# Layer 2 of a four-layer model: the w3 product in three f16 passes, and a part of the local attention's tail on GpSimd

## The chip, the cores and the metric

The kernel runs on one core of a Trainium2 chip. The metric is the device time of one execution in microseconds (us); lower is better. TensorE (PE, with its weight loads shown as PEld), VectorE (DVE), ScalarE (ACT), GpSimd (POOL) and SyncE (SP) each run a program of their own and meet only at semaphores.

## The reference, cut to what matters

Four layers follow each other on 4096 tokens of 128 features. Each is `x = x + attention(norm(x)) + ffn(norm(x))`. The change lies in layer 2 alone: an attention over the last three tokens, and a feed-forward net of five products with 512 hidden features.

```python
def _L2_attn_ref(x, Wq, bq, Wk, bk, Wv, bv, Wo, bo):
    ...
    q = (x @ Wq.T + bq).reshape(B, T, H, d).transpose(0, 2, 1, 3)
    ...
    scores = jnp.stack([jnp.einsum('bhtd,bhtd->bht', q, _shift(k, j)) * scale for j in range(WINDOW)], axis=-1)
    ...
    att = jax.nn.softmax(scores, axis=-1)
    y = sum((att[..., j:j + 1] * _shift(v, j) for j in range(WINDOW)))
    y = y.transpose(0, 2, 1, 3).reshape(B, T, C)
    return y @ Wo.T + bo

def _L2_ffn_ref(x, w1_w, w1_s, w2_w, w2_s, h1_w, h1_s, h2_w, h2_s, w3_w, w3_s):
    ...
    h = jax.nn.silu(_tlin(x, w1_w, w1_s)) * _tlin(x, w2_w, w2_s)
    h = jax.nn.gelu(_tlin(h, h1_w, h1_s), approximate=False)
    h = jax.nn.gelu(_tlin(h, h2_w, h2_s), approximate=False)
    return _tlin(h, w3_w, w3_s)
```

## The kernel before

Layer 2 treats the tokens in eight chunks of 512 (`NCH` = 8, `CHUNK` = 512, each `TPC` = 4 tiles of 128). Every engine runs the same list of steps for each chunk, in an order written by hand; `Fori` loops hold the first six chunks in pairs and two more are written out. A chunk on PE is: the products with Wq, Wk, Wv and with w1, w2 (`from_x`); the 16 products of `h1` and, in their middle, the sums over heads (`head_sums`) and the transposes of the next chunk's normalized tokens; the 16 products of `h2`; the products with `w3` (L2094); and the products of the attention's result `y` with Wo (L2098), into the same bank `OUT_B`. All but the last two and the transposes are made in three f16 passes: hi times hi, hi times lo, lo times hi (L2029 to L2031), where `hi` is the value in f16 and `lo` what is left of it. For each `w3` product PE waits for `g2_done`, the Gelu of hidden tile `kt` that ACT writes in f32 into `h3` (L2161). Each f32 matmul stands in the trace as two records.

The tail of the attention on DVE comes at the end of a chunk. ACT takes the exponentials of the three scores in one instruction (L2157, `e`). DVE adds them (L2237, L2238), takes the reciprocal (L2239, `rden`), multiplies each with the values shifted by 0, 1 and 2 tokens (L2241), adds the three (L2242, L2243), multiplies by `rden` into `y` (L2245) and signals `y_ready`. Each step waits for the one ahead of it (`link`, semaphore `tail_step`). When PE has finished the chunk (`d_mm`), DVE adds bank `OUT_B` to `x` (L2251).

GpSimd in this layer multiplies w3 by its scale once (L2010) and adds the output bias to each chunk of `x` when that chunk has been normalized (L2015, x8).

Of the kernel before, what the change touches and what calls it, by code (L numbers as in the profile page):

```python
# [7 lines left out]
F16 = mybir.dt.float16  # L8
I32 = mybir.dt.int32
ALU = mybir.AluOpType  # L10
ACT = mybir.ActivationFunctionType
AX = mybir.AxisListType

P = 128
BATCH, SEQ, DM = 16, 256, 128
TILES = BATCH * SEQ // P
CHUNK = 512
NCH = BATCH * SEQ // CHUNK
TPC = CHUNK // P
# [12 lines left out]
def sl(i, n):  # L32

    return bass.ds(i, n)
# [1879 lines left out]
KT2 = HID2 // P  # L1914
WIN = 3
# [53 lines left out]
def layer2(k, norm, before, kk, v, st):  # L1969
# [3 lines left out]
    nc, w, xh, xl = k.nc, k.w, norm.xh, norm.xl  # L1973
    prep, scaled = k.sem("l2_prep"), k.sem("l2_w3_and_bias")
    q_mm, copied, pj_ready, s_mm = k.sem("w_qkv"), k.sem("w_copied"), k.sem("w_pj"), k.sem("w_s")
    m_cp, mx_step, d_ready, e_ready = k.sem("w_m"), k.sem("w_mx"), k.sem("w_d"), k.sem("w_e")
    pj_hi_done, pj_lo_done = k.sem("w_pj_hi"), k.sem("w_pj_lo")
    tail_step, y_ready = k.sem("w_tail"), k.sem("w_y")
# [3 lines left out]
    c_mm, g2_done, d_mm, x_added = k.sem("f2_c"), k.sem("f2_g2"), k.sem("f2_d"), k.sem("f2_x")  # L1982
    OUT_B, W_B = 4, (5, 6, 7)
    scale = 1.0 / float(HD) ** 0.5
    MXS, TLS = 2, 10
    h1, h2, h3 = (k.sb(f"f2_h{n}", [P, KT2, CHUNK], ctx=st) for n in (1, 2, 3))
    h1_hi, h1_lo, h2_hi, h2_lo = (k.sb(f"f2_h{n}_{part}", [P, KT2, CHUNK], F16, ctx=st)
                                  for n in (1, 2) for part in ("hi", "lo"))
    sg = k.sb("f2_sg_sb", [P, 2, CHUNK], ctx=st)
# [5 lines left out]
    e = k.sb("w_e_sb", [P, WIN, 2, SEQ], ctx=st)  # L1995
# [7 lines left out]
    def shifted(a, j):  # L2003
        return a[:, :, WIN - 1 - j:WIN - 1 - j + SEQ]

    def pool_program(pool):
        pool.memset(kk[:, :, 0:WIN - 1], 0.0).then_inc(prep, 1)
        pool.memset(v[:, :, 0:WIN - 1], 0.0).then_inc(prep, 1)

        pool.tensor_tensor(w["w3"][:], w["w3"][:], w["s3"][:].unsqueeze(1).to_broadcast([P, KT2, DM]),  # L2010
                           ALU.mult).then_inc(scaled, 1)
        for c in range(NCH):
            pool.wait_ge(norm.z_ready, c * TPC + TPC)
            xc = k.x[:, c * TPC:c * TPC + TPC, :]
            pool.tensor_tensor(xc, xc, w["a2bo"][:].unsqueeze(1).to_broadcast([P, TPC, DM]),  # L2015
                               ALU.add).then_inc(scaled, 1)

    def pe_program(pe):
        pe.sem_inc(s_mm, 3)
        pe.sem_inc(b_mm, 4)  # L2020
        pe.sem_inc(c_mm, 4)
        pe.sem_inc(d_mm, 1)
        pe.wait_ge(before.parts_made, 1 + len(L2_SPLIT))
        def chunk(i, m, last):
            at = sl(i * CHUNK, CHUNK)

            def product(bank, hi, lo, x_hi, x_lo, first, last):

                pe.matmul(k.ps[:, bank, :], hi, x_hi, start=first, stop=False)  # L2029
                pe.matmul(k.ps[:, bank, :], hi, x_lo, start=False, stop=False)  # L2030
                return pe.matmul(k.ps[:, bank, :], lo, x_hi, start=False, stop=last)  # L2031

            def from_x(bank, name, t):
                hi, lo = (part[name][:, t * P:t * P + P] for part in (k.w_hi, k.w_lo))
                return product(bank, hi, lo, xh[:, at], xl[:, at], True, True)

            def hidden(name, h_hi, h_lo, t, kt):
                hi, lo = (part[name][:, kt, t * P:t * P + P] for part in (k.w_hi, k.w_lo))
                return product(t, hi, lo, h_hi[:, kt, :], h_lo[:, kt, :], kt == 0, kt == KT2 - 1)

            def gate_up(t):
                if t < 2:
                    pe.wait_ge(g2_done, i * 4 + 4)
                else:
                    pe.wait_ge(h_ready, 2 + i * 4 + t - 1)
                from_x(t % 2, "w1", t).then_inc(a_mm, 1)
                from_x(2 + t % 2, "w2", t).then_inc(a_mm, 1)

            pe.wait_ge(norm.lo_done, i + 1)
            pe.wait_ge(d_ready, i + 1)  # L2050
            from_x(W_B[0], "a2q", 0).then_inc(q_mm, 1)
            pe.wait_ge(before.added, 2 + NCH)
            from_x(W_B[1], "a2k", 0).then_inc(q_mm, 1)
            gate_up(0)
            gate_up(1)
            from_x(W_B[2], "a2v", 0).then_inc(q_mm, 1)
            gate_up(2)
            gate_up(3)

            def head_sums():  # L2060
                pe.wait_ge(copied, i * 3 + 3)
                for j in range(WIN):
                    pe.wait_ge(pj_lo_done, i * 3 + j + 1)
                    pe.matmul(k.ps[:, W_B[j], :], k.heads16[:], pj_hi[:, j, :], start=True, stop=False)
                    pe.matmul(k.ps[:, W_B[j], :], k.heads16[:], pj_lo[:, j, :], start=False,
                              stop=True).then_inc(s_mm, 1)

            ORDER = [(t, kt) for t in (0, 1) for kt in range(KT2 - 1)] + [(0, KT2 - 1), (1, KT2 - 1)]
            ORDER += [(t, kt) for t in (2, 3) for kt in range(KT2)]
            for n, (t, kt) in enumerate(ORDER):  # L2070
                if n == 2 * KT2:
                    head_sums()
                    if not last:
                        pe.wait_ge(x_added, i + 1)
                        norm.turn(pe, i + 1, OUT_B, 1 - m)
                if kt == 0 and t < 2:
                    pe.wait_ge(h_ready, 2 + i * 4 + 3 + t)
                pe.wait_ge(lo1_done, i * 4 + kt + 1)
                ins = hidden("h1", h1_hi, h1_lo, t, kt)
                if kt == KT2 - 1:  # L2080
                    ins.then_inc(b_mm, 1)
            for t, kt in ORDER:
                pe.wait_ge(lo2_done, i * 4 + max(t, kt) + 1)
                ins = hidden("h2", h2_hi, h2_lo, t, kt)
                if kt == KT2 - 1:
                    ins.then_inc(c_mm, 1)
            pe.wait_ge(scaled, 1)
            pe.wait_ge(x_added, i + 1)
            if not last:
                pe.wait_ge(norm.lo_done, i + 2)  # L2090
            for kt in range(KT2):
                pe.wait_ge(g2_done, 4 + i * 4 + kt + 1)
                for t in range(TPC):
                    pe.matmul(k.ps[:, OUT_B, t * P:t * P + P], h3[:, kt, t * P:t * P + P], w["w3"][:, kt, :],  # L2094
                              start=(kt == 0 and t == 0), stop=False, skip_group_check=True)
            pe.wait_ge(y_ready, 1 + i + 1)
            for t in range(TPC):
                ins = pe.matmul(k.ps[:, OUT_B, t * P:t * P + P], y[:, t * P:t * P + P], w["a2o"][:],  # L2098
                                start=False, stop=True, skip_group_check=True)
            ins.then_inc(d_mm, 1)  # L2100

        with pe.Fori(0, NCH // 2 - 1) as pair:
            for m in range(2):
                chunk(pair * 2 + m, m, False)
        for m in range(2):
            chunk(NCH - 2 + m, m, m == 1)

    def act_program(act):
        act.sem_inc(g2_done, 4)
        act.wait_ge(prep, 2)  # L2110
        def chunk(i, m, last):
# [38 lines left out]
            for t in range(KT2):  # L2150
# [4 lines left out]
                               scale=w["hs1"][:, t:t + 1]).then_inc(hi2_done, 1)  # L2155
            act.wait_ge(d_ready, 1 + i + 1)
            act.activation(e[:], e[:], ACT.Exp, scale=scale).then_inc(e_ready, 1)  # L2157
            for t in range(KT2):
                act.wait_ge(c_mm, 4 + i * 4 + t + 1)
                act.wait_ge(d_mm, i + 1)  # L2160
                act.activation(h3[:, t, :], k.ps[:, t, :], ACT.Gelu, scale=w["hs2"][:, t:t + 1]).then_inc(g2_done, 1)  # L2161

        with act.Fori(0, NCH // 2 - 1) as pair:
# [5 lines left out]
    def dve_program(dve):  # L2169
# [6 lines left out]
        def chunk(i, m, last):  # L2176
            n = 0

            def link(ins):

                nonlocal n
                n += 1
                ins.then_inc(tail_step, 1)
                dve.wait_ge(tail_step, i * TLS + n)
# [11 lines left out]
            def low_part2(t):  # L2196
                dve.wait_ge(g1_done, i * 4 + t + 1)
                dve.wait_ge(hi2_done, i * 4 + t + 1)
                dve.tensor_tensor(h2_lo[:, t, :], h2[:, t, :], h2_hi[:, t, :], ALU.subtract).then_inc(lo2_done, 1)

            dve.wait_ge(b_mm, i * 4 + 4)
            gated(0)
            gated(1)
# [33 lines left out]
            link(dve.tensor_tensor(den[:], e[:, 0], e[:, 1], ALU.add))  # L2237
            link(dve.tensor_tensor(den[:], den[:], e[:, 2], ALU.add))  # L2238
            link(dve.reciprocal(rden[:], den[:]))  # L2239
            for j in range(WIN):  # L2240
                link(dve.tensor_tensor(e[:, j], e[:, j], shifted(v, j), ALU.mult))  # L2241
            link(dve.tensor_tensor(e[:, 0], e[:, 0], e[:, 1], ALU.add))  # L2242
            link(dve.tensor_tensor(e[:, 0], e[:, 0], e[:, 2], ALU.add))  # L2243
            dve.wait_ge(d_mm, i + 1)
            link(dve.tensor_tensor(y[:].rearrange("p (b t) -> p b t", b=2), e[:, 0], rden[:], ALU.mult))  # L2245
            dve.sem_inc(y_ready, 1)
            assert n == TLS
            dve.wait_ge(d_mm, 1 + i + 1)
            dve.wait_ge(scaled, 1 + i + 1)
            xs = k.x[:, sl(i * TPC, TPC), :]  # L2250
# [404 lines left out]
def layer1(k, l2):  # L2655
# [33 lines left out]
    with ExitStack() as st:  # L2689
        gated = ffn1(k, chunk, attention, last_weights, norm, st)  # L2690
    second = layer2(k, norm, gated, kk, v, l2)
    with k.nc.Block() as block:

# [150 lines left out]
```

## Time and profile before

| | |
|---|---|
| median of 3 runs | 1121.0 us (1120.88 to 1124.98) |
| the profiled execution's own time | 1122.84 us |
| its span | 1121.3 us |
| busy: PE, DVE, ACT, POOL | 89%, 69%, 57%, 36% |
| granted TensorE clock, mean | 0.945 of full speed |

A timeline row gives start and duration in us, engine, line, operation, output and inputs, how many were merged, and in square brackets how long the engine was idle ahead of it and what ended that. Durations of neighbouring instructions on one engine may overlap a little, since the next one starts while the last one drains. Layer 2 takes some 285 us of the span, from about 557 us to 842 us.

### The profile page before, as it was taken

Reading aid. Unit: us, or ns where it says so; the run is one execution under the profiler, and the core shown is the slowest. Engines: PE = TensorE matmul, PEld = TensorE weight load, DVE = VectorE, ACT = ScalarE, POOL = GpSimd, SP = SyncE. Lnnn points to the kernel's source line nnn. Section 1 sums busy time; section 2 is a strip of 40 time slices with the busy share of each in tenths; the row PEclk is TensorE's granted clock in tenths of the full one; section 3 lists DMA queues with packets and bytes.
Section 4 is the critical chain, followed back from the end, with each engine's and each line's share of the span. In section 5 each row is a group of like instructions: output and inputs, shape, how many; then the busy total and the mean of one; then the engine's idle time right before and its main releaser. Section 6 shows DMA issues by size and latency. Waiting matters only on the chain. (4 is left out here: it accounts for less than half of the span.)

```text
span 1121.3 us, 30553 instructions
## 1 busy us (share of the span) xinstructions
PE 994.9 (89%) x10716; PEld 593.4 (53%) x10717; DVE 774.1 (69%) x1399; ACT 642.9 (57%) x1148; POOL 398.3 (36%) x563
## 2 busy tenths in 40 slices
PE   5389599999859999989899999999998699999895
PEld 2256488895534555546645555455555355555442
DVE  9754145543788799936677778777777788997345
ACT  3722144442537677763476576766755377777564
POOL 2154577775055455546000000000000555555111
PEclk9689599999979899999999999999998699999998
DMA  9578854542663233352000000000007533332002
GB/s 279 211 233 261 283 142 133 174 138 79 205 221 88 86 113 108 90 163 76 1 1 2 0 0 0 0 0 0 1 1 239 176 92 109 108 108 76 1 1 76
DMA packets 166618, 114.27 MB, mean 102 GB/s; under 512 B 15732, under 2 KB 160382, under 8 KB 166546
## 3 DMA queue, kind: packets, MB, share of 16 engines
q1 hardware_dynamic: 161938, 104.40, 30.9%
q0 software_dynamic: 4608, 8.93, 2.3%
q8 instruction: 42, 0.69, 0.3%
q14 instruction: 30, 0.25, 0.1%
HBM read 77.04 MB, written 37.29 MB: 102 GB/s over the span
## 5 line engine op out<-in xcount | busy, mean ns | idle before, releaser
L1628 ACT ACTIVATE at_p<-banks 128x512 f32<-128x512 f32 x384 | 222.9, 597 | 88.7 <-PE banks L1497 84.8
L1643 DVE TENSOR_REDUCE at_mx<-banks 128x12 f32<-128x1536 f32 x128 | 224.1, 1758 | 31.1 <-PE banks L1482 29.2
L1433 POOL TENSOR_SCALAR_AFFINE_SELECT at_p<-at_p 128x512 f32<-128x512 f32 x256 | 160.1, 637 | 141.5 <-ACT at_p L1628 135.2
L1497 PE MATMUL banks<-at_qbl,at_kst 128*128 128x512 f16 x384 | 144.9, 395 | 1.5 <-ACT at_p L1628 1.5
L2029 PE MATMUL banks<-f_h_hi,w_hi_h 128*128 128x512 f16 x256 | 97.3, 380 | 4.8 <-DVE f_h_lo L2194 2.7
L2015 POOL TENSOR_TENSOR x_res<-x_res,w_a2bo 128x512 f32<-128x512 f32 x8 | 10.2, 1277 | 254.0 <-DVE ln_z L1948 254.0
L2030 PE MATMUL banks<-f_h_lo,w_hi_h 128*128 128x512 f16 x256 | 97.0, 379 | 0.0
L2031 PE MATMUL banks<-f_h_hi,w_lo_h 128*128 128x512 f16 x256 | 97.0, 379 | 0.0
L422 POOL DMA_INDIRECT expert_rows<-xn_tok,slot x64 | 65.9, 1029 | 82.0 <-DVE slot L976 42.3
L1005 DVE TENSOR_TENSOR ex_h_sb<-ex_sg,banks 128x512 f32<-128x512 f32 x56 | 38.2, 687 | 69.3 <-ACT ex_sg L503 45.2
L1510 PE MATMUL banks<-at_p,at_va 128*32 128x256 f32 x1024 | 82.4, 383 | 0.0
L1497 PEld LDWEIGHTS banks<-at_qbl,at_kst 128*128 128x128 f16 x384 | 36.3, 97 | 64.4 <-ACT at_p L1628 52.5
L1475 PE MATMUL banks<-at_ksc,at_qst 32*128 32x128 f16 (+1 forms) x1024 | 46.4, 257 | 22.0 <-DVE at_mx L1643 10.7
L662 PE MATMUL banks<-w_Wd,ex_h_sb 128*128 (+1 forms) x448 | 59.0, 288 | 6.9 <-DVE ex_h_sb L1005 6.9
L503 ACT ACTIVATE ex_sg<-banks 128x512 f32<-128x512 f32 x56 | 33.6, 603 | 51.8 <-PE banks L745 30.5
L1508 PE MATMUL banks<-at_p,at_va 128*32 128x128 f32 x1024 | 57.7, 288 | 2.9 <-POOL at_p L1433 2.9
L662 PEld LDWEIGHTS banks<-w_Wd,ex_h_sb 128*128 128x128 f32 x448 | 55.4, 202 | 9.1 <-DVE ex_h_sb L1005 7.1
L433 POOL DMA_INDIRECT expert_outs<-ex_x_lo,rows_back_to x48 | 48.0, 1001 | 16.5 <-issue 16.5
L1425 POOL COPY at_va<-v_all 128x128 f32 (+1 forms) x64 | 16.9, 295 | 87.9 <-ACT v_all L1237 87.6
L2029 PEld LDWEIGHTS banks<-f_h_hi,w_hi_h 128*128 128x128 f16 x256 | 25.0, 98 | 43.4 <-DVE f_h_lo L2194 13.0
L1508 PEld LDWEIGHTS banks<-at_p,at_va 128*32 128x32 f32 x1024 | 23.0, 108 | 42.7 <-issue 37.0
L1475 PEld LDWEIGHTS banks<-at_ksc,at_qst 32*128 32x128 f16 x1024 | 15.8, 93 | 54.6 <-DVE at_mx L1643 37.0
(421 smaller groups left out, 2365.3 us busy)
## 6 DMA issues: line engine op xcount, KB each, us to landing
xnT<-kernel_padded SPq DMA_DIRECT2D x8, 1024.0 KB
at_qst<-at_q_stacked SPq DMA_DIRECT2D x32, 256.0 KB, 3.0
at_ksc<-at_k_stacked SPq DMA_DIRECT2D x32, 256.0 KB, 3.3
at_kst<-at_k_stacked SPq DMA_DIRECT2D x32, 256.0 KB, 2.8
at_qbl<-at_q_stacked SPq DMA_DIRECT2D x128, 64.0 KB, 1.9
expert_rows<-ex_h_sb SPq DMA_DIRECT2D x1, 5760.0 KB, 18.0
gate_up_then_rows<-expert_rows SPq DMA_DIRECT2D x20, 260.0 KB, 3.4
ssm_powers<-kernel_padded SPq DMA_DIRECT2D x4, 1024.0 KB, 6.4
```

What stands on the lines that cost most here:

```text
L422: pool.indirect_dma_start(rows_in, bass.IndirectOffsetOnAxis(ap=slot[:, n, t:t + 1], axis=0), z[:, t, :], None).then_inc(rows_sent[quarter ...
L662: ins = pe.matmul(k.ps[:, OB[m], t * P:t * P + P], h[:, m, it, t * P:t * P + P], wd[:, sl(at, DM)], start=(it == 0), stop=(it == IT - 1), ...
L1433: pool.affine_select(out=blk, in_=blk, compare_op=ALU.is_ge, fill=0.0, base=0, pattern=[[0, 4], [1, P]], channel_multiplier=-1).then_inc(p ...
L1475: pe.matmul(k.ps[:, banks.start + j, at:at + keys], qst[m][rows, g, at:at + P], ksc[m][rows, g, 0:keys], start=(at == 0), stop=False, skip ...
L1497: pe.matmul(o, kst[m][:, g, kt * P:kt * P + P], qbl[m][:, g, :, qt * P:qt * P + P], start=True, stop=True).then_inc(t_mm, 1)
L1508: pe.matmul(o[:, P:SEQ], va[m][:, 1, 4 * g + j, :], p1[:, g, j, :], start=(g % 2 == 0), stop=False, skip_group_check=True)
L1510: ins = pe.matmul(o, va[m][:, 0, 4 * g + j, :], p0[:, g, j, :], start=False, stop=(g % 2 == 1), skip_group_check=True)
L1628: act.activation(dst, k.ps[:, turn_bank(old, g * 3 + n), :].rearrange("p (j q) -> p j q", j=4), ACT.Exp, scale=scale).then_inc(p_ready, 1)
L1643: dve.tensor_reduce(mx[:, batch[1], :, g * 4:g * 4 + 4].rearrange("p n j -> p j n"), k.ps[:, score_banks(batch, g), 0:3 * P].rearrange("p ...
L2029: pe.matmul(k.ps[:, bank, :], hi, x_hi, start=first, stop=False)
L2030: pe.matmul(k.ps[:, bank, :], hi, x_lo, start=False, stop=False)
L2031: return pe.matmul(k.ps[:, bank, :], lo, x_hi, start=False, stop=last)
```

## The change

The products with w3 are split in high and low parts as the other ones are. GpSimd makes `w3_hi` and `w3_lo` once; ACT applies Gelu to each tile twice, first into f16 (`h3_hi`), then into f32 (`h3`, which now lies in `xnT`); DVE subtracts (`low_part3`) into `h3_lo`; PE makes three f16 passes. The three products of the exponentials with the values and the two additions leave DVE for GpSimd (`weighted_values`), which signals each on `ev_done`. Three of DVE's four `low_part3` stand between the reciprocal and `y`, the fourth behind `y`.

```diff
@@ -1982,8 +1982,12 @@
     c_mm, g2_done, d_mm, x_added = k.sem("f2_c"), k.sem("f2_g2"), k.sem("f2_d"), k.sem("f2_x")
     OUT_B, W_B = 4, (5, 6, 7)
     scale = 1.0 / float(HD) ** 0.5
-    MXS, TLS = 2, 10
-    h1, h2, h3 = (k.sb(f"f2_h{n}", [P, KT2, CHUNK], ctx=st) for n in (1, 2, 3))
+    MXS, TLS, EVS = 2, 5, 5
+    h1, h2 = (k.sb(f"f2_h{n}", [P, KT2, CHUNK], ctx=st) for n in (1, 2))
+    h3 = k.xT[:, 0:KT2 * CHUNK].rearrange("p (t n) -> p t n", t=KT2)
+    w3_hi, w3_lo = (k.sb(f"w_{part}_w3", [P, KT2, DM], F16, ctx=st) for part in ("hi", "lo"))
+    h3_hi, h3_lo = (k.sb(f"f2_h3_{part}", [P, KT2, CHUNK], F16, ctx=st) for part in ("hi", "lo"))
+    hi3_done, lo3_done, ev_done = k.sem("f2_h3_hi"), k.sem("f2_h3_lo"), k.sem("w_ev")
     h1_hi, h1_lo, h2_hi, h2_lo = (k.sb(f"f2_h{n}_{part}", [P, KT2, CHUNK], F16, ctx=st)
                                   for n in (1, 2) for part in ("hi", "lo"))
     sg = k.sb("f2_sg_sb", [P, 2, CHUNK], ctx=st)
@@ -2008,12 +2012,33 @@
         pool.memset(v[:, :, 0:WIN - 1], 0.0).then_inc(prep, 1)
 
         pool.tensor_tensor(w["w3"][:], w["w3"][:], w["s3"][:].unsqueeze(1).to_broadcast([P, KT2, DM]),
-                           ALU.mult).then_inc(scaled, 1)
-        for c in range(NCH):
+                           ALU.mult).then_inc(prep, 1)
+        def add_bias(c):
             pool.wait_ge(norm.z_ready, c * TPC + TPC)
             xc = k.x[:, c * TPC:c * TPC + TPC, :]
             pool.tensor_tensor(xc, xc, w["a2bo"][:].unsqueeze(1).to_broadcast([P, TPC, DM]),
                                ALU.add).then_inc(scaled, 1)
+
+        add_bias(0)
+        pool.wait_ge(prep, 3)
+        pool.wait_ge(before.added, 2 + NCH)
+        pool.tensor_copy(w3_hi[:], w["w3"][:]).then_inc(prep, 1)
+        pool.wait_ge(prep, 4)
+        pool.tensor_tensor(w3_lo[:], w["w3"][:], w3_hi[:], ALU.subtract).then_inc(scaled, 1)
+
+        def weighted_values(c):
+            pool.wait_ge(copied, c * 3 + 3)
+            pool.wait_ge(tail_step, c * TLS + 3)
+            for j in range(WIN):
+                pool.tensor_tensor(e[:, j], e[:, j], shifted(v, j), ALU.mult).then_inc(ev_done, 1)
+            for j in (1, 2):
+                pool.wait_ge(ev_done, c * EVS + 2 + j)
+                pool.tensor_tensor(e[:, 0], e[:, 0], e[:, j], ALU.add).then_inc(ev_done, 1)
+
+        for c in range(NCH):
+            if c + 1 < NCH:
+                add_bias(c + 1)
+            weighted_values(c)
 
     def pe_program(pe):
         pe.sem_inc(s_mm, 3)
@@ -2084,15 +2109,21 @@
                 ins = hidden("h2", h2_hi, h2_lo, t, kt)
                 if kt == KT2 - 1:
                     ins.then_inc(c_mm, 1)
-            pe.wait_ge(scaled, 1)
+            pe.wait_ge(scaled, 2)
             pe.wait_ge(x_added, i + 1)
             if not last:
                 pe.wait_ge(norm.lo_done, i + 2)
             for kt in range(KT2):
-                pe.wait_ge(g2_done, 4 + i * 4 + kt + 1)
+                pe.wait_ge(hi3_done, i * 4 + kt + 1)
                 for t in range(TPC):
-                    pe.matmul(k.ps[:, OUT_B, t * P:t * P + P], h3[:, kt, t * P:t * P + P], w["w3"][:, kt, :],
-                              start=(kt == 0 and t == 0), stop=False, skip_group_check=True)
+                    o, own = k.ps[:, OUT_B, t * P:t * P + P], slice(t * P, t * P + P)
+                    pe.matmul(o, h3_hi[:, kt, own], w3_hi[:, kt, :], start=(kt == 0 and t == 0), stop=False,
+                              skip_group_check=True)
+                    pe.matmul(o, h3_hi[:, kt, own], w3_lo[:, kt, :], start=False, stop=False, skip_group_check=True)
+                pe.wait_ge(lo3_done, i * 4 + kt + 1)
+                for t in range(TPC):
+                    pe.matmul(k.ps[:, OUT_B, t * P:t * P + P], h3_lo[:, kt, t * P:t * P + P], w3_hi[:, kt, :],
+                              start=False, stop=False, skip_group_check=True)
             pe.wait_ge(y_ready, 1 + i + 1)
             for t in range(TPC):
                 ins = pe.matmul(k.ps[:, OUT_B, t * P:t * P + P], y[:, t * P:t * P + P], w["a2o"][:],
@@ -2158,6 +2189,7 @@
             for t in range(KT2):
                 act.wait_ge(c_mm, 4 + i * 4 + t + 1)
                 act.wait_ge(d_mm, i + 1)
+                act.activation(h3_hi[:, t, :], k.ps[:, t, :], ACT.Gelu, scale=w["hs2"][:, t:t + 1]).then_inc(hi3_done, 1)
                 act.activation(h3[:, t, :], k.ps[:, t, :], ACT.Gelu, scale=w["hs2"][:, t:t + 1]).then_inc(g2_done, 1)
 
         with act.Fori(0, NCH // 2 - 1) as pair:
@@ -2197,6 +2229,11 @@
                 dve.wait_ge(g1_done, i * 4 + t + 1)
                 dve.wait_ge(hi2_done, i * 4 + t + 1)
                 dve.tensor_tensor(h2_lo[:, t, :], h2[:, t, :], h2_hi[:, t, :], ALU.subtract).then_inc(lo2_done, 1)
+
+            def low_part3(t):
+                dve.wait_ge(g2_done, 4 + i * 4 + t + 1)
+                dve.wait_ge(hi3_done, i * 4 + t + 1)
+                dve.tensor_tensor(h3_lo[:, t, :], h3[:, t, :], h3_hi[:, t, :], ALU.subtract).then_inc(lo3_done, 1)
 
             dve.wait_ge(b_mm, i * 4 + 4)
             gated(0)
@@ -2237,14 +2274,14 @@
             link(dve.tensor_tensor(den[:], e[:, 0], e[:, 1], ALU.add))
             link(dve.tensor_tensor(den[:], den[:], e[:, 2], ALU.add))
             link(dve.reciprocal(rden[:], den[:]))
-            for j in range(WIN):
-                link(dve.tensor_tensor(e[:, j], e[:, j], shifted(v, j), ALU.mult))
-            link(dve.tensor_tensor(e[:, 0], e[:, 0], e[:, 1], ALU.add))
-            link(dve.tensor_tensor(e[:, 0], e[:, 0], e[:, 2], ALU.add))
+            for t in range(KT2 - 1):
+                low_part3(t)
+            dve.wait_ge(ev_done, i * EVS + EVS)
             dve.wait_ge(d_mm, i + 1)
             link(dve.tensor_tensor(y[:].rearrange("p (b t) -> p b t", b=2), e[:, 0], rden[:], ALU.mult))
             dve.sem_inc(y_ready, 1)
             assert n == TLS
+            low_part3(KT2 - 1)
             dve.wait_ge(d_mm, 1 + i + 1)
             dve.wait_ge(scaled, 1 + i + 1)
             xs = k.x[:, sl(i * TPC, TPC), :]
```

DVE, the end of a chunk written out (`w_e_sb` are the exponentials, `w_den` and `w_rden` their sum and its reciprocal, `f_h_lo` the low parts). Before:

```order
L2238 TENSOR_TENSOR w_den<-w_den,w_e_sb 128x512
L2239 RECIPROCAL w_rden<-w_den 128x512
L2241 TENSOR_TENSOR w_e_sb<-w_e_sb,w_v_sb 128x512 x3
L2242 TENSOR_TENSOR w_e_sb<-w_e_sb 128x512
L2243 TENSOR_TENSOR w_e_sb<-w_e_sb 128x512
L2245 TENSOR_TENSOR w_y_sb<-w_e_sb,w_rden 128x512
L2251 TENSOR_TENSOR x_res<-x_res,banks 128x512
```

The same place in the changed kernel:

```order
L2275 TENSOR_TENSOR w_den<-w_den,w_e_sb 128x512
L2276 RECIPROCAL w_rden<-w_den 128x512
L2236 TENSOR_TENSOR f_h_lo<-xnT,f_h_hi 128x512 x3
L2281 TENSOR_TENSOR w_y_sb<-w_e_sb,w_rden 128x512
L2236 TENSOR_TENSOR f_h_lo<-xnT,f_h_hi 128x512
L2288 TENSOR_TENSOR x_res<-x_res,banks 128x512
```

Five operations have left DVE's tail and four subtractions have come in, one of them between `y` and the addition to `x`.

GpSimd, the start of layer 2 (`w_w` is w3 here, `w_hi_w` and `w_lo_w` its parts). Before:

```order
L1804 TENSOR_TENSOR w_lo_h<-w_h,w_hi_h 128x2048
L2007 MEMSET w_k_sb 128x2x2
L2008 MEMSET w_v_sb 128x2x2
L2010 TENSOR_TENSOR w_w<-w_w,w_s 128x512
L2015 TENSOR_TENSOR x_res<-x_res,w_a2bo 128x512 x8
L2692 UNCONDITIONAL_BRANCH
```

In the changed kernel:

```order
L2012 MEMSET w_v_sb 128x2x2
L2014 TENSOR_TENSOR w_w<-w_w,w_s 128x512
L2019 TENSOR_TENSOR x_res<-x_res,w_a2bo 128x512
L2025 CAST w_hi_w<-w_w 128x512
L2027 TENSOR_TENSOR w_lo_w<-w_w,w_hi_w 128x512
L2019 TENSOR_TENSOR x_res<-x_res,w_a2bo 128x512
L2033 TENSOR_TENSOR w_e_sb<-w_e_sb,w_v_sb 128x512 x3
L2036 TENSOR_TENSOR w_e_sb<-w_e_sb 128x512 x2
```

The bias of the next chunk is added ahead of a chunk's five new operations, and the two last rows are those five, once per chunk.

On PE the 16 f32 products with w3 become 48 in f16, eight of the high part and four of the low part (L2125) for each hidden tile in turn, and the last four of them need the last low part.

## Rows read from the trace of the kernel before

**Rows 1.** Busy time of PE, PEld, DVE, ACT, POOL; then PE's clock.

```profile
560.00:600.00 40.00, 39.30 (x201) 19.86 (x199) 29.71 (x48) 26.85 (x40) 1.27 (x1) 1.00 0.00 1
```

**Rows 2.** Timeline of PE: chunk 1's end, and the first and last chunk's w3.

```profile
588.55 3.73 PE L2094 MATMUL banks<-w_w,f_h 128*128 128x128 f32 x32
...
624.00 3.73 PE L2094 MATMUL banks<-w_w,f_h 128*128 128x128 f32 x32
627.58 1.06 PE L2098 MATMUL banks<-w_a2o,w_y_sb 128*128 128x128 f32 x8
628.47 0.38 PE L2029 MATMUL banks<-f_x_hi,w_hi_a2q 128*128 x1
...
835.71 3.73 PE L2094 MATMUL banks<-w_w,f_h 128*128 128x128 f32 x32
```

**Rows 3.** Timeline of DVE, chunk 1: the normalizing, and the tail.

```profile
606.63 1.11 DVE L1948 TENSOR_SCALAR ln_z<-x_res,ln_mv,ln_rstd 128x128 f32 x4
...
618.93 0.69 DVE L2238 TENSOR_TENSOR w_den<-w_den,w_e_sb 128x512 f32<-128x512 f32 x1
619.65 3.35 DVE L2239 RECIPROCAL w_rden<-w_den 128x512 f32<-128x512 f32 x1
623.04 2.14 DVE L2241 TENSOR_TENSOR w_e_sb<-w_e_sb,w_v_sb 128x512 f32<-128x512 f32 x3
...
626.67 0.69 DVE L2245 TENSOR_TENSOR w_y_sb<-w_e_sb,w_rden 128x512 f32<-128x512 f32 x1
```

**Rows 4.** Timeline of ACT at the same place.

```profile
621.62 0.69 ACT L2161 ACTIVATE f_h<-banks,w_hs 128x512 f32<-128x512 f32 x1 [1.01 <-PE banks L2031]
624.21 0.69 ACT L2161 ACTIVATE f_h<-banks,w_hs 128x512 f32<-128x512 f32 x1 [1.90 <-PE banks L2031]
624.91 1.28 ACT L2127 ACT_TABLE_LOAD   x1
```

**Rows 5.** Timeline of PE in layer 0: f16 matmuls of 128 columns.

```profile
149.80 0.22 PE L744 MATMUL banks<-ex_x_hi,w_hi_g 128*128 128x128 f16 x1
149.86 0.22 PE L745 MATMUL banks<-ex_x_hi,w_lo_g 128*128 128x128 f16 x1
149.91 0.22 PE L743 MATMUL banks<-ex_x_hi,w_hi_g 128*128 128x128 f16 x1
```

**Rows 6.** Timeline of POOL: adding the bias in chunk 1.

```profile
607.82 1.27 POOL L2015 TENSOR_TENSOR x_res<-x_res,w_a2bo 128x512 f32<-128x512 f32 x1 [34.19 <-DVE ln_z L1948]
```

**Rows 7.** Timeline of POOL, layer 1: two-input operations, and casts between.

```profile
503.93 0.61 POOL L1802 CAST w_hi_w<-w_w 128x512 f16<-128x512 f32 x1
504.62 1.15 POOL L1804 TENSOR_TENSOR w_lo_w<-w_w,w_hi_w 128x512 f16<-128x512 f32 x1
505.72 1.07 POOL L1802 CAST w_hi_w<-w_w 128x512 f16<-128x512 f32 x1
```

**Rows 8.** Timeline of DVE in the same microseconds, and a like one undisturbed.

```profile
504.70 1.62 DVE L1865 TENSOR_TENSOR at_hi_sb<-xnT,at_hi_sb 128x512 f16<-128x512 f16 x1
506.30 0.69 DVE L1874 TENSOR_TENSOR f_h_sb<-f_sg,banks 128x512 f32<-128x512 f32 x1
...
525.92 0.68 DVE L1865 TENSOR_TENSOR at_hi_sb<-xnT,at_hi_sb 128x512 f16<-128x512 f16 x1
```

**Rows 9.** DVE's tiny operation L1692: ns least/median/most.

```profile
L1692 DVE TENSOR_TENSOR at_mx<-at_mx x32: 175/377/2464, 324.3 to 1028.2; 128x16 f32<-128x16 f32 x32
```

**Rows 10.** Groups of DVE: reciprocals from a bank and from SBUF.

```profile
L1658 DVE RECIPROCAL at_rden<-banks 128x32 f32<-128x32 f32 x32 | 11.2, 349 | 5.4 <-PE banks L1532 5.4
...
L913 DVE RECIPROCAL gate_inv<-gate_red 128x32 f32<-128x32 f32 x1 | 0.4, 353 | 0.0
```

**Rows 11.** Busy time by engine where PE had gaps, and its clock.

```profile
260.00:264.00 4.00, 2.71 (x37) 2.54 (x36) 0.69 (x1) 1.63 (x5) 2.28 (x3) 1.00 0.12 37
...
1052.00:1056.00 4.00, 3.58 (x16) 1.37 (x14) 0.38 (x1) 2.41 (x6) 0.00 (x0) 1.00 0.00 0
1056.00:1060.00 4.00, 3.17 (x14) 1.78 (x15) 1.00 (x6) 1.12 (x3) 0.00 (x0) 0.83 0.01 2
1060.00:1064.00 4.00, 4.00 (x8) 1.71 (x7) 3.90 (x7) 2.01 (x3) 0.00 (x0) 0.74 0.01 2
```

## The prediction

> **What bounds the kernel now.** I read the busy time by stretch first. In layer 2 PE is busy for 39.30 of 40 us at the full clock, 2.4 GHz, while DVE has 29.71, ACT 26.85 and POOL 1.27 [rows 1]. So PE's own list sets the pace there, and what another engine is given costs nothing until PE waits for it. Next I read PE's timeline at a chunk's end. The w3 products start at 588.55 in chunk 0 and at 835.71 in chunk 7, seven chunks later, so a chunk takes 35.31 us [rows 2]. In chunk 1 w3 runs from 624.00 to 627.58 (3.58 us), the products with Wo follow at once, and the next chunk's first matmul starts at 628.47 (0.89 us later) [rows 2]. Then the same microseconds on DVE: the sum of the exponentials is ready at 618.93 + 0.69 = 619.62, the reciprocal ends at 623.00, and `y` ends at 626.67 + 0.69 = 627.36 [rows 3]. PE asks for `y` at 627.58. **The tail of the attention has 0.22 us of slack**: PE is the bound, and DVE is right behind it. This is the number to keep.
>
> The profiled execution took 1122.84 us with a span of 1121.3, and the median of the runs is 1121.0; the change in layer 2 is worked out in the span and added to the median.
>
> **The change part by part.**
>
> *PE.* 16 f32 matmuls that take 3.58 us are removed [rows 2]. 48 f16 matmuls of 128 columns come in. Layer 0 has this form at the full clock; starts are 149.80, 149.86, 149.91, so 0.055 to 0.06 us each, 0.056 taken [rows 5]. 48 x 0.056 = 2.69 us: PE alone would gain 0.89 us a chunk, 7.1 us in all.
>
> The Trainium skill says otherwise (TensorE: Matmul & The Clock Gate, Back-to-back issue gap): a stream of pairs of weight load and matmul runs at about 81 ns each at 128 columns. By that page the 48 would take some 3.9 us, more than the f32 form, and there would be no gain on PE at all. The trace's rows have the same pairs at 0.056 us and disagree with it.
>
> *ACT.* Four more Gelu of some 0.7 us a chunk. The last f32 Gelu now starts at 624.21 after waiting 1.90 us for PE, and the table load behind it ends at 626.19 [rows 4]. With the f16 one ahead of each, the last high part is there at about 624.9 and the last f32 one by about 625.6. PE comes to the last high part after three tiles of 12 matmuls, 624.00 + 2.02 = 626.0. ACT has the next product to wait for only past 628.47. The cover is ACT's idle time: no cost; without it 0.7 us each.
>
> *GpSimd, once.* The cast and subtraction of w3 are some 0.6 and 1.15 us [rows 7] at the start of the layer, and the first w3 product stands at 588.55 [rows 2], near the end of its chunk of 35 us: nothing.
>
> *GpSimd's new part.* One two-input operation on 128x512 in f32 takes 1.27 us [rows 6]; with f16 output 1.15, and its successor starts 0.05 before its recorded end [rows 7]. From DVE's normalizing (606.63 + 1.11) to GpSimd's start at 607.82 is a handover of 0.08 [rows 3, 6]; I take the same 0.08 from one GpSimd operation to one that depends on it, an estimate. The three products start at 619.70, each 1.22 after the last one, and end at 619.70 + 2.44 + 1.27 = 623.41. The two additions, if nothing disturbs them, end at 624.76 and 626.11. DVE's own five operations, which they replace, ended by 626.67, where `y` starts [rows 3], because they stood behind the reciprocal. So far this is even.
>
> *The two engines against each other.* Here lies the cost. A DVE subtraction with two SBUF inputs takes 0.68 us undisturbed, but at 504.70 one took 1.62 [rows 8]: a GpSimd operation had started at 504.62 and ended at 505.77 [rows 7], and the DVE one ended at 506.32, 0.55 later. The GpSimd cast behind it took 1.07 where its equal took 0.61 [rows 7], ending 0.47 after the DVE one. So they took turns, whole instructions at a time. A second place: L1692 has 16 columns, takes 175 ns at least, and 2464 at most, under GpSimd's long addition of layer 1 [rows 9]. DVE's operations on a bank, such as L1874 right behind, keep their 0.69 us [rows 8]. The four `low_part3` read `h3` and `h3_hi`, both in SBUF, and three stand exactly where GpSimd works.
>
> In chunk 1's time: the first low part is issued at 623.04, waits for the third product until 623.41 and ends 0.55 later, 623.96. The first addition, held up, ends 623.96 + 1.27 - 0.14 = 625.09 (0.14 of its start is overlapped: 0.61 - 0.47). The second low part ends at 625.64, the second addition at 626.77, the third low part at 627.32. Then `y`, 627.30 + 0.69 = 627.99, and the fourth low part, 628.70. PE needs it for its last four w3 matmuls: 628.70 + 0.07 handover + 4 x 0.056 + 0.89 for Wo = 629.88, against 628.47. That is **+1.41 us a chunk**. If DVE keeps its turn for all three low parts, the additions end at 626.33 and 627.67, `y` at 628.44, the fourth low part at 629.17, and PE at 630.35: +1.88. I take the middle, 1.65. The rest of the next chunk is paced from PE's start, so nothing makes it good: 8 x 1.65 = 13.2 us, 1121.0 + 13.2 = 1134.2; taken 1135.
>
> PE's gain is thus not lost but waits: it is idle for some 2.3 us in the tail, and the low parts, not its matmuls, end the stage.
>
> **The rivals.**
>
> *The clock falls in these gaps.* Between 624.00 and 629.88 PE would work 3.58 us, 61%. In layer 3 PE was busy 3.58 and 3.17 of 4 us with gaps between, and then the granted clock was 0.83 and 0.74 over 8 us [rows 11]: at its two levels (1.00 and 0.50) that is 1.36 + 2.08 = 3.4 us at 1.2 GHz, a loss of 1.7 us. Against it: 2.71 of 4 us in layer 0 left it at 1.00 [rows 11]. If it happens in four to eight chunks, 7 to 14 us more: 1142 to 1149.
>
> *GpSimd and DVE do not block each other here*, for example since the operands differ. Then the additions end at 626.11, `y` at 626.86, the fourth low part at 627.6, PE at 628.8: +0.3 a chunk, 1123. Rows 8 speak against it.
>
> *Faster*: the tail on GpSimd is quick enough to show PE's 0.89 us. PE breaks even if the last low part ends by 627.29, so the additions by 625.8. From 619.70 with two handovers that is five operations of at most 1.19 us with no blocking, and for the full gain 1.0 us, by which 1121.0 - 7.1 = 1113.9. The rows have 1.15 (with f16 output) and 1.27 [rows 6, 7]. It needs both conditions.
>
> *The reciprocal blocks GpSimd too.* Then GpSimd's chain starts at 623.0 and not 619.70, low parts of 0.55 come between, `y` ends at about 631.4 and PE at about 633.3: +4.8 a chunk, 1160. Against it: a reciprocal of 32 elements takes 349 ns from a bank and 353 from SBUF [rows 10], so it seems to use no second way into SBUF.
>
> For this rival the skill has the rule (SBUF — State Buffer, SBUF: two separate sides): the pair of ports that DVE and GpSimd share is an exclusive lock for a whole instruction, taken by DVE for two SBUF inputs or in a 2-port mode. The rows above show the first half of that; whether the long reciprocal counts as the second no row here shows directly.
>
> **How the numbers follow.** The forecast (turns taken, clock kept, 1132 to 1138) has 0.62; the same with falling clock 0.18; no blocking 0.08; faster 0.05; the reciprocal blocking 0.04; something slower that I don't see, 0.03. The range 1122 to 1150 takes in no blocking and nearly all of the clock case and leaves out some 0.12; the likeliest case's own range is 1131 to 1139. A measurement of this kernel can tell about 0.5% (5.6 us) from no change. Faster takes 0.05 and a little of its neighbour, 0.06; same takes no blocking and small outcomes of the forecast, 0.12; slower 0.82.
>
> **What would show it.** In the changed kernel's profile PE should wait before L2125 (the low-part matmuls) for DVE's L2236, most before the last one, and a chunk should take 36.7 to 37.2 us in place of 35.31. The `low_part3` between reciprocal and `y` should be recorded with 0.9 to 1.7 us and not 0.69, and GpSimd's two additions with 1.6 to 1.9. The matmuls L2120 and L2122 should stand 0.056 us apart while nothing waits. The three products on GpSimd should start under the reciprocal and keep 1.27 us; if they take over 3 us, the reciprocal blocks. A granted clock under 1.00 between 560 and 850 us would show the first rival. The prediction is wrong if low parts keep 0.69 us while GpSimd works, or if PE shows no wait there.

## The result, and the profile after

The changed kernel takes 1132.31 us in the median of 8 runs (1129.26 to 1136.5), the kernel before 1121.14 us beside it (8 runs). The ratio is 1.011, with a 95% interval of 1.0088 to 1.0132: slower by 1.1%, or 12.3 us. The forecast was 1135 with a range of 1122 to 1150. Among the runs of this document three single executions were far slower than the rest of their kernel (1197.45 us with h3 in its bank, 2410.11 with the order changed as well, 5247.74 of the kernel before); the ratios leave them out, the medians do not.

The chunk is the place to look. The operation that makes `y` stands in the trace once per chunk; here are count, ns least/median/most, and first and last start. Before:

```profile
L2245 DVE TENSOR_TENSOR w_y_sb<-w_e_sb,w_rden x8: 692/692/693, 591.2 to 838.3; 128x512 f32<-128x512 f32 x8
```

The same operation in the changed kernel:

```profile
L2281 DVE TENSOR_TENSOR w_y_sb<-w_e_sb,w_rden x8: 678/678/679, 588.3 to 846.2; 128x512 f32<-128x512 f32 x8
```

From first to last there are seven chunks: 247.1 / 7 = 35.30 us a chunk before and 257.9 / 7 = 36.84 after, 1.54 us more. Eight times that is 12.3 us, as much as the ratio says (by its interval, 9.9 to 14.8 us). The profiled executions themselves are 13.0 us apart. They differ outside the layer too: behind the last `y` lie 283.0 us before and 288.1 after, and 280.8 to 286.0 us in the six other kernels below, which are the same there.

The stretch of layer 2 that answers to [rows 1], columns as there:

```profile
560.00:600.00 40.00, 37.11 (x208) 17.91 (x206) 31.22 (x48) 28.55 (x44) 8.04 (x6) 1.00 0.00 1
```

PE has fallen from 39.30 to 37.11 busy us of 40: it waits now. The clock is still 1.00. The tail of chunk 1 on DVE, to be read against [rows 3]:

```profile
617.09 0.69 DVE L2275 TENSOR_TENSOR w_den<-w_den,w_e_sb 128x512 f32<-128x512 f32 x1
617.82 3.35 DVE L2276 RECIPROCAL w_rden<-w_den 128x512 f32<-128x512 f32 x1
621.36 4.04 DVE L2236 TENSOR_TENSOR f_h_lo<-xnT,f_h_hi 128x512 f16<-128x512 f32 x3 [0.19 <-DVE w_rden L2276]
625.33 0.68 DVE L2281 TENSOR_TENSOR w_y_sb<-w_e_sb,w_rden 128x512 f32<-128x512 f32 x1
626.30 0.69 DVE L2236 TENSOR_TENSOR f_h_lo<-xnT,f_h_hi 128x512 f16<-128x512 f32 x1 [0.29 <-DVE w_y_sb L2281]
```

And GpSimd in the same microseconds, the three products and the two additions:

```profile
617.92 3.46 POOL L2033 TENSOR_TENSOR w_e_sb<-w_e_sb,w_v_sb 128x512 f32<-128x512 f32 x3 [10.66 <-DVE w_den L2275]
621.46 3.39 POOL L2036 TENSOR_TENSOR w_e_sb<-w_e_sb 128x512 f32<-128x512 f32 x2
```

Three low parts of 0.69 us took 4.04 us together. They stand beside GpSimd's two additions, and those took 3.39 us. The three products ran under the reciprocal and took 3.46 us, undisturbed. The same two stretches cut finer, the first two low parts, the two additions and the third low part:

```profile
621.36 2.37 DVE L2236 TENSOR_TENSOR f_h_lo<-xnT,f_h_hi 128x512 f16<-128x512 f32 x2 [0.19 <-DVE w_rden L2276]
621.46 1.72 POOL L2036 TENSOR_TENSOR w_e_sb<-w_e_sb 128x512 f32<-128x512 f32 x1
623.26 1.60 POOL L2036 TENSOR_TENSOR w_e_sb<-w_e_sb 128x512 f32<-128x512 f32 x1
623.65 1.75 DVE L2236 TENSOR_TENSOR f_h_lo<-xnT,f_h_hi 128x512 f16<-128x512 f32 x1
```

The ends alternate: the first addition at 623.18, the second low part 0.55 later at 623.73, the second addition 1.13 later at 624.86, the third low part 0.54 later at 625.40. The first low part started ahead of the first addition and was not lengthened. PE's view of it, which answers to [rows 2]:

```profile
622.17 0.22 PE L2120 MATMUL banks<-w_hi_w,f_h_hi 128*128 128x128 f16 x1
622.22 0.22 PE L2122 MATMUL banks<-w_lo_w,f_h_hi 128*128 128x128 f16 x1
622.28 0.22 PE L2120 MATMUL banks<-w_hi_w,f_h_hi 128*128 128x128 f16 x1
...
623.79 0.40 PE L2125 MATMUL banks<-w_hi_w,f_h_lo 128*128 128x128 f16 x4 [0.34 <-DVE f_h_lo L2236]
...
625.46 0.40 PE L2125 MATMUL banks<-w_hi_w,f_h_lo 128*128 128x128 f16 x4 [0.83 <-DVE f_h_lo L2236]
...
627.05 0.40 PE L2125 MATMUL banks<-w_hi_w,f_h_lo 128*128 128x128 f16 x4 [0.74 <-DVE f_h_lo L2236]
627.28 1.11 PE L2129 MATMUL banks<-w_a2o,w_y_sb 128*128 128x128 f32 x8
628.23 0.38 PE L2054 MATMUL banks<-f_x_hi,w_hi_a2q 128*128 x1
```

The w3 stage starts at 622.17 and the next chunk at 628.23: 6.06 us, where it was 628.47 - 624.00 = 4.47 [rows 2]. Three of the four groups of low-part matmuls wait for DVE, the last with Wo behind it.

### The profile page after: what moved, and what is told of

Its sections match the earlier page's. It is cut to its first block and busy times, and to the rows that moved or that the text cites. A ratio compares the mean times of both kernels' runs of the same rounds, so it can differ in the third digit from the quotient of the medians.

```text
span 1134.3 us, 30901 instructions
## 1 busy us (share of the span) xinstructions
PE 989.5 (87%) x10844; PEld 584.3 (52%) x10845; DVE 786.1 (69%) x1391; ACT 660.4 (58%) x1180; POOL 452.5 (40%) x605
## 5 line engine op out<-in xcount | busy, mean ns | idle before, releaser
L2033 POOL TENSOR_TENSOR w_e_sb<-w_e_sb,w_v_sb 128x512 f32<-128x512 f32 x24 | 27.7, 1181 | 103.6 <-DVE w_den L2275 103.6
```

## Experiments

The theory to test: DVE operations with two operands in SBUF and GpSimd's operations on SBUF run one after the other, so the low parts and GpSimd's additions hold each other up, and the last low part ends the chunk. The rivals: GpSimd's own length; the f16 passes on PE; the mere place of the fourth low part; the clock. Each kernel is set against runs of the kernel before on the same chip.

**GpSimd's part alone.** From the changed kernel: w3's product, the Gelu and PE's waits as before, no low parts.

```diff
-            for t in range(KT2 - 1):
-                low_part3(t)
             dve.wait_ge(ev_done, i * EVS + EVS)
...
-            low_part3(KT2 - 1)
```

> GpSimd's part alone: w3 stays in f32, GpSimd makes the products with the values and their sums, DVE has no low parts of h3. If turn-taking between GpSimd and the low parts is the cost: GpSimd's additions keep 1.18 us, y is ready some 1 us before PE asks for it, a chunk takes 35.3 us and the time is that of before, 1121 (1118 to 1124). If GpSimd's own length were the cost, PE would wait for y here too and the time would be 1130 or more.

Measured: 1121.47 us against 1119.64, ratio 1.002 (0.9991 to 1.0048). The operation for `y`:

```profile
L2272 DVE TENSOR_TENSOR w_y_sb<-w_e_sb,w_rden x8: 692/693/693, 587.8 to 835.4; 128x512 f32<-128x512 f32 x8
```

247.6 / 7 = 35.37 us a chunk, as before the change. GpSimd's additions here, with ACT still writing the f32 Gelu into SBUF beside them:

```profile
L2036 POOL TENSOR_TENSOR w_e_sb<-w_e_sb x16: 1261/1266/1271, 585.2 to 834.1; 128x512 f32<-128x512 f32 x16
```

So GpSimd's length alone isn't the cost, ACT's writes do not lengthen the additions, and handing GpSimd the work gains nothing by itself either, since PE is the bound.

**The f16 passes alone.** DVE keeps the products and sums and has the low parts too.

```diff
-            weighted_values(c)
...
             for t in range(KT2 - 1):
                 low_part3(t)
-            dve.wait_ge(ev_done, i * EVS + EVS)
+            for j in range(WIN):
+                link(dve.tensor_tensor(e[:, j], e[:, j], shifted(v, j), ALU.mult))
+            link(dve.tensor_tensor(e[:, 0], e[:, 0], e[:, 1], ALU.add))
+            link(dve.tensor_tensor(e[:, 0], e[:, 0], e[:, 2], ALU.add))
```

> The f16 passes alone: DVE keeps the products with the values and their sums, and has the four low parts too. Turn-taking theory: low parts at 0.69 us since GpSimd is idle, but DVE's tail is 4 x 0.63 us longer than before and had 0.22 us of slack; with the fourth low part behind y a chunk grows by 2.6 to 3.1 us, 1142 to 1147. If instead the f16 matmuls on PE are the cost of the change, this kernel costs about the same as it, 1132.

Measured: 1161.25 us against 1119.64, ratio 1.0353 (1.0313 to 1.0393), well beyond both expectations. The low parts were at 0.69 us, as foretold, since GpSimd is idle beside them:

```profile
L2235 DVE TENSOR_TENSOR f_h_lo<-xnT,f_h_hi x32: 683/689/693, 589.6 to 879.1; 128x512 f16<-128x512 f32 x32
L2283 DVE TENSOR_TENSOR w_y_sb<-w_e_sb,w_rden x8: 691/693/693, 595.0 to 878.1; 128x512 f32<-128x512 f32 x8
```

But a chunk took 283.1 / 7 = 40.44 us, 5.1 more than before, where DVE's longer list explains about 3. Busy time by stretch around the end of one chunk (PE first, the clock third from the end):

```profile
632.00:634.00 2.00, 0.90 (x17) 0.72 (x13) 1.93 (x3) 1.25 (x2) 0.00 (x0) 1.00 0.00 0
634.00:636.00 2.00, 0.00 (x0) 0.00 (x0) 1.64 (x4) 0.00 (x0) 0.00 (x0) 1.00 0.00 0
636.00:638.00 2.00, 1.35 (x10) 1.36 (x11) 0.59 (x1) 0.00 (x0) 0.00 (x0) 0.79 0.00 0
638.00:640.00 2.00, 2.00 (x8) 0.99 (x7) 1.15 (x4) 0.02 (x1) 0.00 (x0) 0.50 0.00 0
640.00:642.00 2.00, 2.00 (x9) 0.84 (x8) 0.41 (x3) 1.62 (x3) 0.00 (x0) 0.86 0.00 0
```

The wait on PE's timeline:

```profile
636.65 0.40 PE L2124 MATMUL banks<-w_hi_w,f_h_lo 128*128 128x128 f16 x4 [3.75 <-DVE f_h_lo L2235]
```

PE waited 3.75 us for the last low part, and behind that the clock is at 1.2 GHz: (0.21 + 0.50 + 0.14) x 2 / 0.50 = 3.4 us at the lower level, some 1.7 us lost. That is chunk 1; in chunks 3 to 6 the same reading gives 6.8 us at the lower level, of which some 1.6 lie inside the wait and cost nothing: 5.2 / 2 = 2.6 us lost. This made the clock a suspect with a number.

**The same, with the wait filled.** 16 products of 512 columns into a free bank stand on PE ahead of the wait for the last low part; their results are used by nobody.

```diff
+                if kt == KT2 - 1:
+                    pe.wait_ge(d_ready, 1 + i + 1)
+                    for n in range(FILL):
+                        pe.matmul(k.ps[:, W_B[0], :], k.heads16[:], pj_hi[:, n % WIN, :], start=True, stop=True)
                 pe.wait_ge(lo3_done, i * 4 + kt + 1)
```

> The f16 passes alone with DVE doing the rest (that kernel: 1161, 40.4 us a chunk), with 16 products of 512 columns (3.5 us, results unused) put on PE into a free bank where it waited 3.75 us for the last low part. If the part of the loss that DVE's list doesn't explain (about 2 us a chunk) is the granted clock falling after the long wait, the clock stays at 1.00 and a chunk takes 38.4 us, 1145 (1141 to 1149), although PE has more work. If it isn't the clock, the time stays at 1161 or grows.

Measured: 1145.08 us against 1120.97, ratio 1.0221 (1.018 to 1.0262), where it was 1.0353: some 15 us less, with more work on PE. A stretch of layer 2 by engine, PE first, clock third from the end:

```profile
560.00:600.00 40.00, 38.70 (x217) 18.82 (x216) 31.10 (x52) 26.98 (x40) 1.27 (x1) 1.00 0.00 1
```

PE's timeline with the filling products and what is left of the wait:

```profile
624.00 3.62 PE L2125 MATMUL banks<-w_pj_hi,w_heads 128*128 128x512 f16 x16
627.91 0.40 PE L2128 MATMUL banks<-w_hi_w,f_h_lo 128*128 128x128 f16 x4 [0.30 <-DVE f_h_lo L2239]
```

And `y`, first and last start:

```profile
L2287 DVE TENSOR_TENSOR w_y_sb<-w_e_sb,w_rden x8: 691/691/694, 587.6 to 855.9; 128x512 f32<-128x512 f32 x8
```

268.3 / 7 = 38.33 us a chunk with the clock at 1.00. So of the 5.1 us of the kernel without filling 3.0 are DVE's list and 2.1 the clock, close to what its rows give: 1.7 us in chunks 0 to 2 and 2.6 in chunks 3 to 6, 2.2 in the mean.

**The whole change, with h3 in its PSUM bank.** ACT writes the f32 Gelu over its input, DVE reads it there; it has one operand in SBUF then.

```diff
-                act.activation(h3[:, t, :], k.ps[:, t, :], ACT.Gelu, scale=w["hs2"][:, t:t + 1]).then_inc(g2_done, 1)
+                act.activation(k.ps[:, t, :], k.ps[:, t, :], ACT.Gelu, scale=w["hs2"][:, t:t + 1]).then_inc(g2_done, 1)
...
-                dve.tensor_tensor(h3_lo[:, t, :], h3[:, t, :], h3_hi[:, t, :], ALU.subtract).then_inc(lo3_done, 1)
+                dve.tensor_tensor(h3_lo[:, t, :], k.ps[:, t, :], h3_hi[:, t, :], ALU.subtract).then_inc(lo3_done, 1)
```

> The whole change, but ACT writes the f32 Gelu of h2 back into its PSUM bank, so that DVE's low parts read only one operand in SBUF; order, count and size of everything stay. Turn-taking theory: the low parts go from 1.2 us in the median to 0.69 and GpSimd's additions from 1.60 to 1.18 us, y and the fourth low part end about 1.2 us sooner, a chunk takes 35.6 us (before 35.3, changed 36.8), 1124 (1121 to 1127). If the placement of the low parts or GpSimd's length is the cost, nothing changes: 1132.

Measured: 1124.19 us against 1119.64, ratio 1.0033 (1.0013 to 1.0054). This is the run that decides. The low parts and GpSimd's additions in the changed kernel (ns least/median/most):

```profile
L2236 DVE TENSOR_TENSOR f_h_lo<-xnT,f_h_hi x32: 692/1238/1764, 584.3 to 847.1; 128x512 f16<-128x512 f32 x32
...
L2036 POOL TENSOR_TENSOR w_e_sb<-w_e_sb x16: 1590/1597/1722, 584.4 to 844.1; 128x512 f32<-128x512 f32 x16
```

The same with h3 in its bank:

```profile
L2236 DVE TENSOR_TENSOR f_h_lo<-banks,f_h_hi x32: 680/686/693, 585.9 to 839.3; 128x512 f16<-128x512 f32 x32
...
L2036 POOL TENSOR_TENSOR w_e_sb<-w_e_sb x16: 1263/1267/1272, 586.0 to 837.1; 128x512 f32<-128x512 f32 x16
...
L2281 DVE TENSOR_TENSOR w_y_sb<-w_e_sb,w_rden x8: 691/692/693, 588.6 to 838.4; 128x512 f32<-128x512 f32 x8
```

Count, order and size are the same, and both sides are back at their undisturbed lengths: 0.69 us, and 1.27 us rather than the 1.18 expected. A chunk takes 249.8 / 7 = 35.69 us. Of the change's 1.54 us, 1.15 are the turn-taking. The other 0.39 are `y` waiting for GpSimd (0.86 us in chunk 1), and the fourth low part behind it. Each engine alone keeps its length with the operands in SBUF (the two kernels above: 1266 ns for the additions, 689 for the low parts); only together do both grow, and leaving one operand in its bank ends it.

**The same, with the fourth low part ahead of `y`.**

```diff
             for t in range(KT2 - 1):
                 low_part3(t)
+            low_part3(KT2 - 1)
             dve.wait_ge(ev_done, i * EVS + EVS)
             dve.wait_ge(d_mm, i + 1)
...
-            low_part3(KT2 - 1)
```

> As the kernel with h3 in its bank, and the fourth low part stands ahead of y. It ends 0.7 us after the last Gelu, 2.2 us after the last product of h2; y ends 0.75 us behind it and PE has nothing but Wo left: the end of a chunk takes 3.9 us in place of 4.47 (before), 1117 (1114 to 1120), the first gain of the f16 passes. If y and not the fourth low part sets the end in any case, it stays with the kernel without the swap.

Measured: 1114.76 us against 1119.64, ratio 0.9951 (0.9922 to 0.9981). Run once more with more rounds:

> The kernel with h3 in its bank and the fourth low part ahead of y once more, for a closer comparison with the kernel before: 34.7 us a chunk against 35.3, 8 x 0.6 = 4.9 us less, 0.44% (0.2 to 0.7%).

Measured: 1115.85 us against 1120.97, ratio 0.9958 (0.9938 to 0.9979). It beats both kernels, the one before by 0.4% and, by the two ratios, the changed one by 1.5%. `y` in the first of the two executions:

```profile
L2282 DVE TENSOR_TENSOR w_y_sb<-w_e_sb,w_rden x8: 681/681/682, 586.8 to 829.7; 128x512 f32<-128x512 f32 x8
```

And PE's timeline at chunk 1's end:

```profile
622.00 0.39 PE L2125 MATMUL banks<-w_hi_w,f_h_lo 128*128 128x128 f16 x4
622.41 1.16 PE L2129 MATMUL banks<-w_a2o,w_y_sb 128*128 128x128 f32 x8
623.40 0.38 PE L2054 MATMUL banks<-f_x_hi,w_hi_a2q 128*128 x1
```

242.9 / 7 = 34.70 us a chunk, 0.60 less than before. No low part is waited for any more; of PE's 0.89 us some 0.2 are still lost in front of Wo, where `y` is late.

**The changed kernel with that order only**, h3 in SBUF.

> The changed kernel (h3 in SBUF) with the fourth low part ahead of y, nothing else. Turn-taking theory: DVE and GpSimd have the same operations to get through one after the other, so y now ends where the fourth low part did, and PE has 4 matmuls less behind it: 36.8 us a chunk or up to 0.3 less, 1131 (1128 to 1134). If the order alone gave the gain of the swap with h3 in its bank (1 us a chunk), 1124.

Measured: 1129.86 us against 1120.97, ratio 1.0077 (1.0055 to 1.0099).

```profile
L2236 DVE TENSOR_TENSOR f_h_lo<-xnT,f_h_hi x32: 677/1242/1762, 584.1 to 842.5; 128x512 f16<-128x512 f32 x32
...
L2282 DVE TENSOR_TENSOR w_y_sb<-w_e_sb,w_rden x8: 677/679/679, 588.7 to 843.1; 128x512 f32<-128x512 f32 x8
```

254.4 / 7 = 36.34 us a chunk, 0.50 less than the changed kernel and 0.2 more than the most I allowed: besides 4 matmuls (0.22 us) it saves the 0.29 us for which the fourth low part had waited behind `y`, which I had left out. The low parts are held up as before. The order is worth half a microsecond here and 0.99 with h3 in its bank; neither edit alone makes up for the change.

## Why the prediction was right

*The bound and its slack.* Right. In the filled kernel DVE's list from the end of the reciprocal (620.54) to the last operation that PE needs (627.86) is 7.32 us, where it was 4.36; 2.96 more, less the slack of 0.22, and 0.29 for the handover and the four matmuls behind it make 3.03. The chunk grew by 3.0 us.

*The f16 products on PE.* Right: from 622.17 on the first ones, which wait for nothing, stand 0.056 us apart. PE's own gain of 0.89 us a chunk was seen only in part: the best kernel keeps 0.60. The rule weighed there (the Trainium skill, TensorE: Matmul & The Clock Gate, Back-to-back issue gap), some 81 ns each, is not what this trace shows: in the kernel with bank and order changed w3 starts at 619.54 and its last group of four at 622.00, so that the 48 take some 2.7 us.

*ACT, and w3's parts on GpSimd.* Put at nothing, and rightly: the last high part is there at 623.06, before PE comes to it at 625.69, and in layer 2 PE waits for DVE alone.

*GpSimd's length.* Off by 0.09 us for the products, 1.18 and not 1.27; right for the additions, 1.27 undisturbed. The products ran under the reciprocal at full speed.

*Turn-taking.* This was the forecast's main term, and the kernel with h3 in its bank shows it. The steps, as offsets from the sum of the exponentials (619.62 in the forecast, 617.78 in the trace): `y` starts 7.68 later in the forecast and 7.55 in the trace; the fourth low part ends at 9.08 and 9.21; the next chunk starts at 10.26 and 10.45. Of the two orders that I left open, alternating turns (+1.41) is the one that happens, with the steps of 0.55 and 1.13 us that the forecast took from [rows 7] and [rows 8]; 1.54 us were measured, so that sum was 0.13 short. The 0.29 us between `y` and the fourth low part was missing from it, and `y` itself came 0.13 sooner than worked out, behind shorter products, which hid a part of that. The taken middle, 1.65, was 0.11 too much a chunk, 0.9 us in all. No run backed the middle, so that it lies as close as the alternating sum is luck.

One sign did not come: the wait for the last low part was to be the longest. It was 0.74 us, behind 0.83 for the third, since the third low part was held up too and the fourth was not.

By the Trainium skill's rule (SBUF — State Buffer, SBUF: two separate sides), a DVE operation with two SBUF inputs and a GpSimd operation on SBUF hold a shared pair of ports in turn, each for a whole instruction. The runs agree, as far as they go: with one input moved to PSUM, 1238 ns fell to 686 and 1597 to 1267.

*The rivals.* The clock did not fall in the changed kernel: PE's longest wait there was 0.83 us in chunk 1, with work between the waits. Such a fall does happen, and costs 2.1 us a chunk where PE waits 3.75 us at a stretch. The reciprocal does not hold GpSimd up: 3.46 us for three products beneath it. That there is no blocking is excluded for this kernel; its price was nearly right, for the kernel with h3 in its bank has no blocking and took 0.39 us a chunk, where the rival had 0.3. The faster outcome did not come from the change. By the rival's own condition it needed the additions done 6.18 us behind the sum of the exponentials (625.8 - 619.62). Without blocking they took 6.30, and with the missing 0.29 this makes 0.41, near the measured 0.39. The gain came, at 0.4%, once the order was changed as well, which takes the fourth low part and its 0.29 us off the end.

*Outside the layer.* The forecast put nothing there. The medians are 11.2 us apart, the ratio gives 12.3 and eight chunks 12.3, so nothing is left to explain within the interval, which is some 2.5 us to either side.

What stays open: why the low part gets its turn before GpSimd's next operation each time was seen, not tested; the order of two waiting operations might differ elsewhere.

## What to carry to other kernels

When work is handed from VectorE to GpSimd, list what VectorE does in the same microseconds: here every subtraction with two operands in SBUF that met a GpSimd operation took turns with it, and both got longer. An operand that comes from a bank anyway can stay there, which here gave back 1.15 us of 1.54 a chunk for one changed line on each side. And before adding a wait to the engine that is the bound, read how much slack its supplier has (0.22 us here), and let the supplier do last what the bound needs last: here `y`, not the fourth low part.

## What the runs showed of the hardware

A long wait of PE costs more than itself. With 3.75 us between matmuls the granted clock was at 1.2 GHz for 3.4 us in chunk 1 and 6.8 us in chunks 3 to 6, and sixteen products in the gap whose results nobody uses made the kernel some 15 us faster (ratio 1.0353 to 1.0221). Three waits of 0.34, 0.83 and 0.74 us in the changed kernel left it at 2.4 GHz.

A VectorE subtraction with two SBUF operands and a GpSimd addition on SBUF, both waiting, ended in turn: the subtraction 0.55 us behind the addition, the addition 1.13 us behind the subtraction. Left alone they take 0.69 and 1.27 us.

GpSimd's product of 128x512 in f32 takes 1.18 us and its addition in place 1.27 us, and ScalarE writes the f32 Gelu of 128x512 back to its bank in 0.65 to 0.69 us in chunk 1, no slower than into SBUF.
